# Expert-choice routing: radial layers on pairs of edge groups with block-diagonal weights, and twelve parts instead of nine

**Profiler page.** One profiled execution on the slowest core, in us unless ns is written; L12 is line 12 of the kernel. 1 busy time (PEld: TensorE's weight loads), 2 busy tenths in 40 slices (PEclk: granted clock), 3 DMA queues, 4 the chain that ended last, 5 costly groups with the idle time before them and its releaser, 6 DMA issues. The chain is left out here.

```text
span 3338.0 us, 55017 instructions
## 1 busy us (share of the span) xinstructions
PE 2836.2 (85%) x19056; PEld 2533.6 (76%) x19056; DVE 2348.2 (70%) x5767; ACT 1684.9 (50%) x3514; POOL 1377.1 (41%) x1290
## 2 busy tenths in 40 slices
PE   7873897199999999999999488876988826999997
PEld 5763332199999999999999466655778826999997
DVE  6873564278888888888888477766966668555654
ACT  4652664145444544445444277756966610444443
POOL 7777267623434433443432445421101101555562
PEclk9986898599999999999999799997999958999999
DMA  8842784301121211221210223315756610111110
GB/s 249 237 101 86 188 205 126 110 23 61 53 75 59 76 58 64 67 91 50 73 34 21 71 87 104 113 37 170 245 167 203 196 70 10 37 45 45 42 46 29
DMA packets 146919, 319.29 MB, mean 96 GB/s; under 512 B 66972, under 2 KB 71694, under 8 KB 144000
## 3 DMA queue, kind: packets, MB, share of 16 engines
q1 hardware_dynamic: 80736, 150.44, 15.3%
q0 software_dynamic: 65280, 144.12, 13.5%
q10 hardware_dynamic: 624, 21.18, 1.8%
HBM read 228.61 MB, written 131.81 MB: 108 GB/s over the span
## 5 line engine op out<-in xcount | busy, mean ns | idle before, releaser
L1336 PE MATMUL bank<-moe_w_high,moe_h_high 128*128 128x256 f32 x1600 | 464.9, 291 | 14.2 <-DVE moe_h_low L1302 12.1
L1337 PE MATMUL bank<-moe_w_low,moe_h_high 128*128 128x256 f32 x1600 | 452.8, 283 | 0.0
L1338 PE MATMUL bank<-moe_w_high,moe_h_low 128*128 128x256 f32 x1600 | 452.7, 283 | 0.0
L1118 POOL DMA_INDIRECT scratch_X<-moe_rows,moe_tab x200 | 220.4, 1102 | 561.8 <-DVE moe_rows L1265 513.0
L1187 ACT ACTIVATE moe_h_raw<-bank,moe_b 128x320 f32<-128x320 f32 x640 | 335.0, 528 | 222.7 <-PE bank L1338 217.8
L1336 PE MATMUL bank<-moe_x_high,moe_w_high 128*128 128x320 f32 x1280 | 396.9, 310 | 2.4 <-DVE moe_x_low L1288 2.4
L1337 PE MATMUL bank<-moe_x_low,moe_w_high 128*128 128x320 f32 x1280 | 396.6, 310 | 0.0
L1338 PE MATMUL bank<-moe_x_high,moe_w_low 128*128 128x320 f32 x1280 | 396.5, 310 | 0.0
L1108 POOL DMA_INDIRECT moe_rows<-scratch_X,moe_tab x200 | 253.7, 1269 | 219.0 <-DMA moe_tab<-scratch_moe_table 157.3
L1336 PEld LDWEIGHTS bank<-moe_w_high,moe_h_high 128*128 128x128 f32 x1600 | 306.6, 192 | 20.2 <-DVE moe_h_low L1302 16.4
L1337 PEld LDWEIGHTS bank<-moe_w_low,moe_h_high 128*128 128x128 f32 x1600 | 307.1, 192 | 0.0
(11 more groups left out here) (388 smaller groups left out, 7805.1 us busy)
## 6 DMA issues: line engine op xcount, KB each, us to landing
rt_rows<-scratch_X SPq DMA_DIRECT2D x40, 512.0 KB, 7.2
scratch_D<-moe_zeros SPq DMA_DIRECT2D x40, 512.0 KB
ns_rows<-scratch_X SPq DMA_DIRECT2D x40, 512.0 KB
ns_dd<-scratch_D POOLq DMA_DIRECT2D x40, 512.0 KB, 4.9
nu_rows<-scratch_X SPq DMA_DIRECT2D x40, 512.0 KB, 4.2
out<-nu_base POOLq DMA_DIRECT2D x40, 512.0 KB
moe_w_raw<-in_moe_w SPq DMA_DIRECT2D x16, 1024.0 KB
rt_comp<-in_sh_row SPq DMA_DIRECT2D x80, 128.0 KB
```

What stands on the lines that cost most here:

```text
L1118: pool.indirect_dma_start(out=DST, out_offset=bass.IndirectOffsetOnAxis(ap=entry(i, k, j, 0), axis=0), in_=rows[r][:, j, :], in_offset=Non ...
L1336: pe.matmul(out, a[0][sa], b[0][sb], start=start, stop=False)
L1337: pe.matmul(out, a[0][sa], b[1][sb], start=False, stop=False)
L1338: return pe.matmul(out, a[1][sa], b[0][sb], start=False, stop=stop)
```

**Timings so far.**

| what | value |
|---|---|
| time, median of three runs | 3351.96 us |
| the profiled execution: its time, its span | 3340.03 us, 3338.0 us |
| busy, share of the span: PE / VectorE / ScalarE / GpSimd | 85% / 70% / 50% / 41% |
| 430 to 450 us: PE, ScalarE, GpSimd busy of 20.00 us; DMA share | 19.13, 15.40, 15.43; 0.87 |
| 590 to 610 us: PE, ScalarE, GpSimd busy of 20.00 us; DMA share | 0.00, 0.00, 15.17; 0.02 |

**Computes.**

```python
# second layer: choose an expert for every node, and a place in its buffer
logits = x @ gate_w + gate_b
probs = jax.nn.softmax(logits, axis=-1)
idx = jnp.argmax(probs, axis=-1)
prb = jnp.take_along_axis(probs, idx[:, None], axis=1)[:, 0]
one_hot = jax.nn.one_hot(idx, E, dtype=jnp.float32)          # E = 8
pos = (jnp.cumsum(one_hot, axis=0) * one_hot).sum(-1).astype(jnp.int32) - 1
kept = pos < C                                                # C = 3125
...
# third layer: three radial layers of every edge (16 -> 64 -> 64 -> 64)
r = jax.nn.silu(edge_rbf @ M1)
r = jax.nn.silu(r @ M2)
r = jax.nn.silu(r @ M3)
```

**Modification.** Two things change in the stage. First, nine parts become twelve, none over four groups; the first six are as they were. Second, the radial layers work on two groups of edges at once: the inputs of the two are stacked on the partitions (2 x 16), the weights of the first two layers become block-diagonal (32 x 128 and 128 x 128), and the third, whose result is wanted twice on 128 partitions, becomes two 128 x 128 products, one for each group. So a pair takes four layers, and one runs in each step from the third on, between the transposes and the product with the gate. The radial layers get two PSUM banks instead of one, and the transposes two instead of three. The product with the gate itself is not touched.

```diff
-SUPERS = (1, 1, 2, 4, 4, 4, 8, 8, 8)
+SUPERS = (1, 1, 2, 4, 4, 4, 4, 4, 4, 4, 4, 4)
...
-        rbf = [m.sb(f"rbf{b}", [R_IN, GR]) for b in range(2)]
-        r1, r2, r3 = m.sb("r1", [H1, GR]), m.sb("r2", [H1, GR]), m.sb("r3", [P, GR])
+        rbf = [m.sb(f"rbf{b}", [2 * R_IN, GR]) for b in range(2)]
+        r1, r2, r3 = m.sb("r1", [P, GR]), m.sb("r2", [P, GR]), [m.sb(f"r3{b}", [P, GR]) for b in range(2)]
...
-        m1, m2, m3 = m.sb("m1", [R_IN, H1]), m.sb("m2", [H1, H1]), m.sb("m3", [H1, P])
+        m1, m2, m3 = m.sb("m1", [2 * R_IN, P]), m.sb("m2", [P, P]), m.sb("m3", [P, 2, P])
...
-        turned, radial, flat, lgb, cnt = psum[0:3], psum[3], psum[4], psum[5:7], psum[7]
+        turned, radial, flat, lgb, cnt = psum[0:2], psum[2:4], psum[4], psum[5:7], psum[7]
 
         def radial_at(n):
 
-            u, odd = divmod(n - 2, 2)
-            return [(v, k) for v, k in (((u, 1),) if odd else ((u - 1, 2), (u, 0))) if 0 <= v < EG]
+            return divmod(n - 2, 4) if 0 <= n - 2 < 2 * EG else None
...
-                    dve.wait_ge(radial_empty, 3 * u + 3)
+                    dve.wait_ge(radial_empty, 4 * (u // 2) + 3 + u % 2)
...
-                        act.activation(xt[g % 4][:, k, :], turned[(2 * g + k) % 3][:, :], ACT.Copy).then_inc(xt_empty, 1)
+                        act.activation(xt[g % 4][:, k, :], turned[k][:, :], ACT.Copy).then_inc(xt_empty, 1)
...
-                def radial_layer(u, k):
-                    act.wait_ge(radial_full, 3 * u + 1 + k)
-                    out = (r1, r2, r3)[k]
-                    if k == 2 and u:
-                        act.wait_ge(scaled_ready, u)
-                    act.activation(out[:, :], radial[0:P if k == 2 else H1, :], ACT.Silu).then_inc(radial_empty, 1)
+                def radial_layer(v, k):
+                    act.wait_ge(radial_full, 4 * v + 1 + k)
+                    u = 2 * v + k - 2
+                    if k >= 2 and u >= 2:
+                        act.wait_ge(scaled_ready, u - 1)
+                    out = (r1, r2, r3[0], r3[1])[k]
+                    act.activation(out[:, :], radial[k % 2][:, :], ACT.Silu).then_inc(radial_empty, 1)
...
-                def radial_layer(u, k):
-                    w, src = ((m1, rbf[u % 2]), (m2, r1), (m3, r2))[k]
-                    at = 3 * u + 1 + k
...
-                    if at > 1:
-                        pe.wait_ge(radial_empty, at - 1)
-                    pe.matmul(radial[0:P if k == 2 else H1, :], w[:, :], src[:, :], start=True, stop=True).then_inc(radial_full, 1)
+                def radial_layer(v, k):
+                    w, src = ((m1[:, :], rbf[v % 2]), (m2[:, :], r1), (m3[:, 0, :], r2), (m3[:, 1, :], r2))[k]
+                    at = 4 * v + k
...
+                    emptied = at if k in (1, 2) else at - 1
+                    if emptied > 0:
+                        pe.wait_ge(radial_empty, emptied)
+                    pe.matmul(radial[k % 2][:, :], w, src[:, :], start=True, stop=True).then_inc(radial_full, 1)
...
-                    steps = radial_at(n)
-                    for u, k in steps[:-1]:
-                        radial_layer(u, k)
+                    if radial_at(n):
+                        radial_layer(*radial_at(n))
                     if 1 <= n <= NG:
                         product(n - 1)
-                    for u, k in steps[-1:]:
-                        radial_layer(u, k)
...
+    both = lambda w: np.block([[w, np.zeros_like(w)], [np.zeros_like(w), w]])
+    a["M1_pair"], a["M2_pair"] = both(f(v["L1_gnn_M1"])), both(f(v["L1_gnn_M2"]))
+    a["M3_pair"] = both(np.concatenate([f(v["L1_gnn_M3"])] * 2, 1)).reshape(P, 2, P)
```

More of the change, by code:

```diff
@@ L714, in radial_in @@
                 def radial_in(u):
-                    if u >= 2:
-                        sp.wait_ge(radial_full, 3 * (u - 2) + 1)
-                    sp.dma_start(rbf[u % 2][:, :], d["rbf"][:, u * GR:(u + 1) * GR]).then_inc(rbf_in[u % 2], 16)
+                    if u % 2 == 0:
+                        v = u // 2
+                        if v >= 2:
+                            sp.wait_ge(radial_full, 4 * (v - 2) + 1)
+                        for h in range(2):
+                            sp.dma_start(rbf[v % 2][h * R_IN:(h + 1) * R_IN, :], d["rbf"][:, (u + h) * GR:(u + h + 1) * GR]).then_inc(rbf_in[v % 2], 16)
                     if u >= NS:
@@ L734, in _ @@
                     rows_in_of(g)
-                for t, name in ((m1, "M1"), (m2, "M2"), (m3, "M3_twice")):
-                    sp.dma_start(t[:, :], d[name]).then_inc(m_in, 16)
+                for t, name in ((m1[:, :], "M1_pair"), (m2[:, :], "M2_pair"), (m3[:, :, :], "M3_pair")):
+                    sp.dma_start(t, d[name]).then_inc(m_in, 16)
                 for u in range(2):
@@ L849, in scale_radial @@
                         dve.wait_ge(r_out[u % NS], 16 * (u // NS))
-                    dve.tensor_tensor(scaled[u % NS][:, :, :], comp[u % NS][:, :, :], over(r3[:, :], 2), ALU.mult).then_inc(scaled_ready, 1)
+                    dve.tensor_tensor(scaled[u % NS][:, :, :], comp[u % NS][:, :, :], over(r3[u % 2][:, :], 2), ALU.mult).then_inc(scaled_ready, 1)
                 for n in range(NG + 9):
@@ L854, in _ @@
                         stats(n)
-                    u, odd = divmod(n - 5, 2)
-                    if not odd and 0 <= u < EG:
-                        scale_radial(u)
+                    v, at = divmod(n - 5, 4)
+                    if at < 2 and 0 <= v < EG // 2:
+                        scale_radial(2 * v + at)
                     if 1 <= n <= NG:
@@ L918, in turn @@
                     for k in range(2):
-                        if 2 * g + k >= 3:
-                            pe.wait_ge(xt_empty, 2 * g + k - 2)
+                        if g:
+                            pe.wait_ge(xt_empty, 2 * g + k - 1)
                         for j in range(G):
-                            last = pe.transpose(turned[(2 * g + k) % 3][:, j * P:(j + 1) * P], rows[g % NB][:, j, k * P:(k + 1) * P], s.ident[:, :])
+                            last = pe.transpose(turned[k][:, j * P:(j + 1) * P], rows[g % NB][:, j, k * P:(k + 1) * P], s.ident[:, :])
                         last.then_inc(xt_full, 1)
@@ L951, in count @@
                     pe.matmul(cnt[:, EXPERTS:2 * EXPERTS], ones[:, :], whole, start=True, stop=True).then_inc(counted, 1)
-                def radial_layer(u, k):
-                    w, src = ((m1, rbf[u % 2]), (m2, r1), (m3, r2))[k]
-                    at = 3 * u + 1 + k
-                    if u == 0:
+                def radial_layer(v, k):
+                    w, src = ((m1[:, :], rbf[v % 2]), (m2[:, :], r1), (m3[:, 0, :], r2), (m3[:, 1, :], r2))[k]
+                    at = 4 * v + k
+                    if v == 0:
                         pe.wait_ge(m_in, 48)
                     if k == 0:
-                        pe.wait_ge(rbf_in[u % 2], 16 * (u // 2 + 1))
-                    if at > 1:
-                        pe.wait_ge(radial_empty, at - 1)
-                    pe.matmul(radial[0:P if k == 2 else H1, :], w[:, :], src[:, :], start=True, stop=True).then_inc(radial_full, 1)
+                        pe.wait_ge(rbf_in[v % 2], 32 * (v // 2 + 1))
+                    emptied = at if k in (1, 2) else at - 1
+                    if emptied > 0:
+                        pe.wait_ge(radial_empty, emptied)
+                    pe.matmul(radial[k % 2][:, :], w, src[:, :], start=True, stop=True).then_inc(radial_full, 1)
                 for n in range(NG + 9):
@@ L2327, in _layout_rest @@
         a[name] = blocks(v[f"L1_gnn_{w}0"], v[f"L1_gnn_{w}1"])
-    for n in ("M1", "M2", "M3", "M4"):
-        a[n] = f(v[f"L1_gnn_{n}"])
     a["wc"] = np.broadcast_to(np.concatenate([f(v["L1_gnn_Wc0"]).T, f(v["L1_gnn_Wc1"]).T])[None], (P, 9, H1))
-    a["M3_twice"] = np.concatenate([f(v["L1_gnn_M3"])] * 2, 1)
+    both = lambda w: np.block([[w, np.zeros_like(w)], [np.zeros_like(w), w]])
+    a["M1_pair"], a["M2_pair"] = both(f(v["L1_gnn_M1"])), both(f(v["L1_gnn_M2"]))
+    a["M3_pair"] = both(np.concatenate([f(v["L1_gnn_M3"])] * 2, 1)).reshape(P, 2, P)
     m4 = f(v["L1_gnn_M4"]).reshape(H1, 4, H1)
```

**Forecast.** GpSimd's scatters were taken to set the stage's end. The closed gap (17.8 us) and TensorE layers saved before groups 4 to 7 (3 us) sum to about 21 us less: 3331 us, range 3319 to 3342 us.

**After the run.** New time over old: 0.9925, so faster.

The change takes the kernel from 3352.98 us to 3325.5 us (medians of four runs each; 3322.25 to 3329.68 after): 27.5 us less, ratio 0.9925, 95% interval 0.9902 to 0.9948 (the quotient of the two medians is 0.9918). Measured a second time it gives 3326.2 us against 3349.95 us, ratio 0.9928 (0.9907 to 0.9949).

The account below looks back on a forecast made before the run.

Parts of the forecast that it names:

- its last unbroken run: GpSimd's scatters at the stage end: 144 from 411.9 us at 1.325 us each, ending at 602.7 us, 17.8 us less.
- the start of the part of groups 4 to 7: GpSimd's idle 9.7 us before 411.9 us: five layers saved ahead of these slots gain up to 5.7 us, taken as 3 us.
- the saved TensorE work: Radial layers, 40 instead of 60 at 1.13 us each: about 23 us less TensorE work, mostly worth nothing, 3 us counted.
- the gap: GpSimd's idle 17.8 us before the first part of eight groups, slots at 493.8 us; parts of four groups close it.
- The feared slower end: Late steps of the stage stretch by over 1 us each; scatters end near 633 us, kernel about 3364 us; slower: chance 0.03.

**Why the prediction was right in its number, and what its reasons missed.**

The main cause of the 27.5 us is that the slots now always come before GpSimd is through with the earlier ones, so its scatters run unbroken from 409.6 to 603.6 us. Before, it waited 17.8 us for the first part of eight groups in one profiled execution. In the other it waited 27.2 us, and 2 and 3 us at the two parts ahead of it, since TensorE's clock fell there and its steps took 5.9 us instead of 5.0 us. The last scatter starts at 602.6 us instead of 619.6 us or 631.7 us: 17.0 us against one execution, 29.1 us against the other. The times say much the same. The runs of before fall into a lower group (12 of 26, median 3341.5 us) and an upper one (14, 3354.6 us), and the 3326.2 us of the change are 15.3 and 28.4 us less.

- That the stage ends on GpSimd and that its last unbroken run sets the end was right. The run was forecast at 144 x 1.325 = 190.8 us and took 194.0 us (1.347 us each); the start of the part of groups 4 to 7 was forecast 3 us earlier and came 2.3 us earlier. In the profile the stage therefore gave 17.0 us where about 21 us were summed.
- That the rest of the kernel stays as it is was right to within some us: from the last scatter to the end the two profiles of before have 2718 and 2717 us, the two of the change 2725 and 2719 us. The three other profiles with the pairs or the twelve parts have 2722 to 2723 us, the one with neither 2718 us, so a loss of some us there isn't excluded.
- That the saved TensorE work is mostly worth nothing, since GpSimd's pace sets the end, was wrong for the kernel as it was timed. The pairs were priced at 3 us on top of the twelve parts. With the twelve parts alone the kernel took 3340.2 us (ratio 0.9964), 14 us more than with both. Three of those runs have the time and mean clock of an execution without the falls; their median, 3330.5 us, is 4 us more than with both, close to the price. Six have those of one with the falls; theirs, 3343.3 us, is 17 us more. So it seems to be the clock that gives the saved work its worth. Only one of the six was profiled; for the others the falls are inferred from times and mean clocks.
- That the twelve parts close the gap and bring 17.8 us was too high: alone they gave 9.8 us (against the 3349.95 us of all runs of before), and about 11 us within either group. With the pairs alone and nine parts the kernel took 3329.0 us (ratio 0.9945), 21.0 us less, and GpSimd's wait fell from 17.8 to 7.6 us. The two close the same gap by different means, smaller parts or faster steps, and so they don't add up: together they give 23.8 us.
- What was missed altogether is the clock. The forecast read its 21 us from a profile of 3340.03 us and took them off the median of 3352 us, though all three timed runs given beside that profile were 8 to 20 us longer than it. Its trace has a granted clock of 1.00 from 412 to 472 us; a second profile of the same kernel, of 3351.08 us, has 0.93, 0.83 and 0.66 in the three stretches of 20 us there, and its last scatter starts 12.05 us later, which is all that it loses. With the 60 layers left in their places and only put on full operands (32 x 128 and 128 x 128), ten of ten runs stayed at the level of the lower group (3334.9 to 3344.0 us), while nine of 16 runs of before beside them were in the upper one (3351.1 to 3358.9 us): that is 11.8 us in the median, without any layer saved.
- So the number fell into the range for a reason only half foreseen: about 4 us too much for the gap in the execution that was profiled, and nothing for the clock in those that weren't. That the two errors pull in opposite ways is luck.
- The feared slower end (three more chains of small operations, only two banks for the transposes) didn't come: the parts follow each other every 17.6 us or less, and the last slots come 31 us earlier than in the profile of before.

Of the clock, the Trainium skill says on its page "TensorE: Matmul & The Clock Gate", in the section "What's actually happening", that in the kernels measured there the gate showed only two levels, half and full. The stretches of 1 us from 429 to 440 us of the second profile of before agree: 0.50 or 1.00 everywhere but in those in which it changes (0.91, 0.68).

What stays open: why one execution of the kernel before has the falls between 408 and 470 us and another hasn't, and why full operands keep them away. The idle 0.65 us of TensorE ahead of the fall at 432 us stands in the other profile of before at the same place, too (427.10 to 427.75 us), with no fall behind it; that profile's first fall in this part comes at 488 us. What the parts alone do at full clock isn't shown either: their one profile has the falls, and the three runs that seem to have none lie 11 us under the lower group of before, not 17 us.

**What to carry to other kernels.**

Look at the spread of the timed runs before trusting the profile: if the profiled execution lies outside of it, the trace shows only one of the kernel's ways to run, and a second trace says where they part. A wait that closes by two means is paid once: ask what each half does alone before adding them. And when GpSimd's scatters end a stage, the number to watch is the start of their last unbroken run; making the work ahead of it finer or faster counts until the run is unbroken, and not after.

**What the runs showed of the hardware.**

- A matmul of 512 columns costs about the same on narrow and on full operands: 0.61 us on 16 x 64 or 64 x 64 and 0.64 us on 64 x 128 from 412 to 452 us of before, 0.64 us on 32 x 128 and 0.59 us on 128 x 128 from 412 to 512 us after, all at full clock. Packing two groups into one matmul brought the first layer of all 20 groups from 21.4 to 12.2 us.
- TensorE's granted clock can fall to 0.50 for 6 to 13 us at a time while the engine is busy for 19 of 20 us: three times between 408 and 470 us in one execution, which from 412 to 472 us got through 200 matmuls where another of the same program, at 1.00, got through 240. The operands of the layers matter: with the 60 layers on full operands none of ten executions is in the upper group, against nine of 16 with narrow ones.
- GpSimd's indirect scatter of 128 entries is issued every 1.28 us when nothing holds it up, and every 1.30 to 1.37 us on average over the unbroken runs of 96 or 144 of them, whichever form the layers had.
